# The add of the query's rotation on GpSimd in three slots of an attention and mixture-of-experts kernel

## The diff under test

In slots 0, 1 and 2 the add of the query's rotation for pair s + 3 leaves DVE's order, and POOL does it ahead of its sine product of the key. POOL's `rotate` existed already and waits for the cosine product and the sine product of the same tile. All other slots stay.

```diff
+        def pool_adds(s):
+
+            return 0 <= s <= 2
+
...
                     pool.wait_ge(xn_ok, 2 * NT)
+                if pool_adds(s):
+                    rotate(s + 3, 0)
                 sin_product(s + 3, 1)
...
                 pt_parts(s, 3)
                 row_max(s + 2, 3)
-                rotate(s + 3, 0)
+                if not pool_adds(s):
+                    rotate(s + 3, 0)
                 cos_product(s + 3, 1)
                 gate_h(f)
                 gate_up(f)
```

## What the kernel has to compute

```python
xn = _layernorm(x)
q = xn @ wq; c_kv = xn @ w_down; k, v = split(c_kv @ w_up)
q, k = rope(q), rope(k)        # r1 = x1*cos - x2*sin ; r2 = x1*sin + x2*cos
attn = softmax(causal(q @ k.T * scale)); a = (attn @ v) @ wo
s = sigmoid(xn @ gate_w.T); top_scores, top_idx = top_k(s, 2)   # the routing
routed = sum over the two chosen experts of weight * w2(silu(w1 xn) * (w3 xn))
shared = sw2(silu(sw1 xn) * (sw3 xn))
out = x + a + routed + shared
```

## The kernel as it stood

| what | value |
|---|---|
| time, median of 3 runs (lowest to highest) | 727.55 us (727.2 to 729.07) |
| profiled execution: its own time, its span | 727.86 us, 724.6 us |
| granted PE clock, mean share of full speed | 0.995 |
| busy share PE / PEld / DVE / ACT / POOL | 96% / 86% / 87% / 83% / 76% |
| chain that ended last: PE / DVE / ACT / POOL | 83% / 8% / 4% / 1% |
| 128x512 add of the rotation on DVE (L1353), on POOL (L1046), median of one | 687 ns, 1294 ns |
| POOL idle ahead of its sine products put down to DVE's add (whole span) | 82.4 us, 51 times |

### One profiled run, no edit

How to read it: one execution, slowest core, us unless ns; L and a number is a source line. 1 busy time by engine, 2 the same in 40 slices (tenths; PEclk the granted TensorE clock), 3 DMA queues, 4 the chain that set the end, 5 groups by cost and what they waited for, 6 DMA issues and landing times.

```text
span 724.6 us, 15679 instructions
## 1 busy us (share of the span) xinstructions
PE 693.2 (96%) x4530; PEld 624.3 (86%) x4530; DVE 629.8 (87%) x1754; ACT 604.2 (83%) x1512; POOL 550.1 (76%) x511
## 2 busy tenths in 40 slices
PE   5598989999999999999999999999999999999996
PEld 4487878888888999999999999999999999998885
DVE  6677999999998889889888988988898898889985
ACT  4467687888888899899989889988998999889983
POOL 3654576878875779888888788888798788888891
PEclk9899999999999999999999999999999999999999
DMA  9553523434335465656457555655656564522103
GB/s 292 185 178 99 170 72 117 163 127 128 116 125 164 123 163 128 196 140 164 118 142 208 132 151 137 185 150 134 163 129 195 141 166 116 133 43 66 60 1 116
DMA packets 65556, 100.28 MB, mean 138 GB/s; under 512 B 9697, under 2 KB 38977, under 8 KB 65473
## 3 DMA queue, kind: packets, MB, share of 16 engines
q1 hardware_dynamic: 58032, 89.70, 40.1%
q0 software_dynamic: 7152, 9.34, 7.8%
q10 hardware_dynamic: 288, 0.26, 0.1%
HBM read 70.50 MB, written 28.78 MB: 137 GB/s over the span
## 4 chain that ended last, share of the span: by engine, by line
PE 83%; DVE 8%; ACT 4%; issue 3%; POOL 1%; DMA 0%; DVEq 0%; ACTq 0%; POOLq 0%
PE qk_proj L474 16%; PE u_acc L474 15%; PE scores L474 15%; PE out_acc L474 12%; PE ffn L474 10%; PE probs_t L580 8%; PE ffn L661 2%; ACT swapped L836 1%; PE ffn L635 1%; DVE rot L1346 1%; DVE acc L1401 1%; PE out_acc L481 1%; DVE bn L1171 1%; ACT split L828 1%; PE ffn L683 1%
## 5 line engine op out<-in xcount | busy, mean ns | idle before, releaser
L1038 POOL TENSOR_TENSOR swapped<-swapped,sin_t 128x512 f32<-128x512 f32 x128 | 167.8, 1311 | 113.6 <-DVE rot L1353 82.4
L1053 POOL TENSOR_TENSOR qk_lo<-rot,qk_hi 128x512 fp32r<-128x512 f32 x128 | 164.6, 1296 | 9.9 <-ACT qk_hi L845 8.0
L1377 DVE TENSOR_TENSOR pt_lo<-probs_t,pt_hi 128x512 fp32r<-128x512 f32 x238 | 117.6, 494 | 47.5 <-ACT pt_hi L867 47.0
L836 ACT ACTIVATE swapped<-qk_proj 64x512 f32<-64x512 f32 x256 | 152.0, 594 | 8.2 <-PE qk_proj L474 3.6
L856 ACT ACTIVATE probs<-scores,nbias 128x512 f32<-128x512 f32 (+3 forms) x256 | 134.8, 527 | 22.4 <-DVE nbias L1362 19.9
L867 ACT ACTIVATE pt_hi<-probs_t 128x512 fp32r<-128x512 f32 x238 | 105.0, 441 | 30.4 <-PE probs_t L580 18.3
L1362 DVE CUSTOM_DVE_ANT_0 scores<-scores,mask 128x512 f32<-128x512 f32 (+3 forms) x256 | 125.4, 490 | 4.4 <-PE scores L474 2.2
L1401 DVE SCALAR_TENSOR_TENSOR acc<-out_acc,rsum,acc 128x256 f32<-128x256 f32 x256 | 111.2, 476 | 6.2 <-PE out_acc L474 4.2
L580 PE MATMUL probs_t<-ident,probs 128*128 128x128 f32 x604 | 105.5, 273 | 3.2 <-DVE pt_lo L1377 3.0
L1346 DVE TENSOR_TENSOR rot<-qk_proj,cos_t 128x512 f32<-128x512 f32 x128 | 87.5, 684 | 11.4 <-ACT swapped L836 10.7
L474 PE MATMUL scores<-qk_hi 128*128 128x512 f32 (+3 forms) x256 | 93.6, 365 | 1.4 <-ACT probs L856 1.1
(11 more groups left out here) (191 smaller groups left out, 1920.9 us busy)
## 6 DMA issues: line engine op xcount, KB each, us to landing
wt<-expert_parts SPq DMA_DIRECT2D x39, 704.0 KB, 4.5
wt<-expert_parts SPq DMA_DIRECT2D x39, 512.0 KB
raw_a<-in_attn SPq DMA_DIRECT2D x8, 768.0 KB, 5.2
xs_sorted<-u_lo SPq DMA_DIRECT2D x3, 1677.0 KB, 7.9
xs<-xs_sorted SPq DMA_DIRECT2D x39, 129.0 KB, 2.5
expert_parts<-split SPq DMA_DIRECT2D x8, 352.0 KB, 2.4
expert_parts<-raw_f SPq DMA_DIRECT2D x8, 352.0 KB, 2.3
ys_tokens<-mask SPq DMA_DIRECT2D x1, 2176.0 KB, 9.4
```

Source lines behind the costliest of these rows:

```text
L836: last = ac.activation(swapped[64 * half:64 * half + 64, which, :], qk_bank[64 - 64 * half:128 - 64 * half, :], ACT.Copy)
L1038: pool.tensor_tensor(swapped[:, which, :], swapped[:, which, :], sin_t[:, :], ALU.mult).then_inc(sinm_ok[which], 1)
L1053: pool.tensor_tensor(qk_lo[:, m % 2, which, :], rot[:, which, :], f32(qk_hi[:, m % 2, which, :]), ALU.subtract).then_inc(rlo_ok[which], 1)
L1377: ve.tensor_tensor(pt_lo[:, c], turn_bank(m, j)[:, 0:n], f32(pt_hi[:, c]), ALU.subtract).then_inc(ptlo_ok, 1)
```

## Measured

Change in run time: +0.8%.

The changed kernel takes 733.79 us (median of 6 runs, 732.34 to 734.46) against 727.84 us for the kernel before (6 runs, 727.20 to 729.07). The ratio is 1.008, with a 95% interval of 1.0069 to 1.009: 5.0 to 6.6 us slower. The forecast was 727.3 us, range 726.0 to 728.6, with a chance of 0.05 for slower by over 0.3%.

What follows compares the result with a forecast made beforehand. It took DVE's routing chain and what follows, with gated also waiting for ACT's tanh, to set slots 0 to 2. Gains of 0.15 us at gated and perhaps 0.1 from the key summed to 0.1 to 0.3: 727.3 us, range 726.0 to 728.6.

Steps and rivals of the forecast that it cites:

- the routing chain on DVE bounds these slots: Slots 0 to 2: DVE's routing chain runs ahead of row_max, so DVE and what follows it set the slot.
- DVE's add lies inside a wait that ACT imposes: Before gated, slots 0 to 2: gated also needs ACT's tanh; dropping the 0.6 us add gains at most 0.05 us each.
- can do the add in that time, so 1.3 us there costs nothing: POOL ahead of the key's sine product: idle for 6.11 us, so its 1.3 us add is free.
- the key's add would start some 1.5 us earlier: Key's rotation: add waits only for the cosine product, starting 1.5 us earlier; perhaps 0.1 us in all remains.
- The way to slower that was named: Key's chain, all three slots: POOL's add (1.3 us against 0.6) delays it, 2.1 us, 729.6 us; chance of slower 0.05.

## Looking back

### Why the prediction was wrong

The main cause: POOL's operations, which read SBUF, ran beside the routing's small DVE operations, and those with two inputs in SBUF waited inside their own duration until POOL's operation was over. In the changed kernel six operations (five with two tensors from SBUF, and a tensor_scalar) grew from between 0.18 and 0.29 us to between 0.71 and 1.38, and the routing from 11.19 to 15.78 us: 4.59 us of a measured loss of 5.95 (733.79 against 727.84), on the chain that sets these slots. Two needless POOL adds at the same places, with nothing of the rotation changed, cost 5.95 us as well (733.90 against 727.95); four fills of 0.53 us a slot in the adds' stead, which read no SBUF, cost 0.8 (728.77). The Trainium skill states this in "SBUF — State Buffer", section "Who interferes with whom": a DVE instruction with two SBUF inputs contends with a GpSimd instruction that reads SBUF, not with one that only writes it; and issue order decides which of the two blocks. The traces agree: an operation of 0.29 us took 1.19 beside POOL's add and 0.29 beside fills, and where DVE's operation began first POOL's was the longer one (1.38 us instead of 1.28). The Trainium skill also says there that a tensor_scalar can contend and that a tensor_reduce never does on Trainium2; the traces agree here too, with a tensor_scalar at 1.26 us where a fill follows POOL's sine product against 0.80 beside the sine product alone, and a tensor_reduce at 0.29 us beside an add as without it.

Point by point:

- That the routing chain on DVE bounds these slots was right, and it is why the loss is not hidden. With POOL's sine product alone made early, the routing grew by 2.64 us and slot 3 began 2.63 us later (3.00 us, of which 0.37 was there before slot 0).
- That DVE's add lies inside a wait that ACT imposes, so that its 0.6 us would not come back, was right: without it DVE idles 0.51 us ahead of `gated`, for `th`, in slots 0, 1 and 2. What the missing add gives back by itself was not measured.
- That POOL, idle for 6.11 us ahead of the key's sine product, "can do the add in that time, so 1.3 us there costs nothing", is the step that failed. The time was free on POOL but not on DVE. The wait for the query's add had kept POOL still while DVE ran the routing; the change filled that time twice, since the sine product came early with the add (their shares, each measured alone: 2.19 us for the add, 2.64 for the sine product).
- That the key's add would start some 1.5 us earlier did not come about: it waits for DVE's cosine product, which stands behind the stretched chain (2.09 us of POOL's idle time in slot 0). Counted from the slot's start it came 0.85 us earlier in slot 0, 0.48 later in slot 1 and 0.28 earlier in slot 2. With the stretches inside these slots (0.65, 1.99 and 1.23 us) taken off, it is 1.5 us earlier in each, so the size was right and the stretch is what was left out.
- The way to slower that was named, POOL's longer add on the key's chain at 2.1 us, is not what the change ran into. With POOL held back until the chain was over, where the add does come late, the kernel took 730.18 us against 728.18, with the routing at 11.15 us. There POOL's late work lies on the chain that ended last, so the 2.0 us may be that mechanism's; nothing else was varied to show it.

The trace of before had the sign. Of its 128x128 operations in the routing two were long (timeline of DVE, then of POOL, before):

```profile
60.20 0.80 DVE L1256 TENSOR_SCALAR ysb<-mask 128x128 f32<-128x128 f32 x1
...
63.17 0.22 DVE L1268 TENSOR_SCALAR ysb<-ysb 128x128 f32<-128x128 f32 x1
...
86.70 0.78 DVE L1310 TENSOR_TENSOR ysb<-ysb,steps_r 128x128 f32<-128x128 f32 x1
```

```profile
59.64 1.28 POOL L1038 TENSOR_TENSOR swapped<-swapped,sin_t 128x512 f32<-128x512 f32 x1 [1.30 <-ACT swapped L836]
...
85.47 1.85 POOL L995 TENSOR_TENSOR wa_lo<-raw_a,wa_hi 128x768 fp32r<-128x768 f32 x1
```

Those of like shape took 0.22 and 0.29 us, and the two long ones end at 61.00 and 87.48, 0.08 and 0.16 us behind POOL's operations (60.92 and 87.32). DVE's large operations beside POOL, which take one input from PSUM, were not stretched (0.68 us for the cosine product of slot 0 beside POOL's sine product before the change, and 0.68 with POOL idle after it), so they give no sign of it.

What stays open: in the changed kernel's profiled execution a further 1.5 us went where PE's granted clock averaged 0.57 for 4 us, most of it at the lower of its two levels (1.2 GHz), after PE had been idle for 1.48 us behind the stretched chain. With the needless adds PE was idle for 1.44 us at the same place and its clock stayed at the upper level there. Between 60 and 104 us the clock fell in the profiled execution of each of the four kernels with stretched operations (averages over 4 us: 0.57 in the changed kernel, 0.69 with the sine product alone early, 0.57 with the add alone early, 0.60 with the needless adds) and in none of the three without (the kernel before, POOL held back until the chain was over, the fills). So the fall goes with the stretches, but its place and its price differ from kernel to kernel. That the stretched chain brings it was only argued, from one profiled execution of each kernel, and of the 5.95 us some 1.4 are not shown to have one cause.

### What to carry to other kernels

An idle stretch of POOL is not free if the work moved there reads SBUF and DVE at that time runs operations with two inputs in SBUF, however small, and is the bottleneck: a POOL operation of 1.3 us can add nearly its whole length to a DVE operation of 0.2 (0.18 to 1.28 us at most here). Before moving work to POOL, list what DVE runs beside its new place, and look in the trace for operations that are longer than others of the same shape and end just behind a POOL operation. A wait that seems to hold POOL back without need may be what keeps the two apart: taking it away here, with nothing else changed, cost 3.3 us (the sine product alone early, 731.50 us against 728.18).

### What the runs showed of the hardware that was not expected

- A blocked DVE operation shows as busy, not as idle: no wait in the trace is put down to POOL for it, and DVE's busy time grew by 2.6 us (629.8 to 632.4) although it had three adds less.
- It matters what POOL's operation does: beside adds a 128x128 tensor_tensor took 1.18 and 1.31 us, beside fills 0.29, while a tensor_scalar rose from 0.80 us beside POOL's sine product alone to 1.26 where a fill followed it.
- Where DVE's operation began first, POOL's was the longer one, by less: in the changed kernel the sine product took 1.38 us in slot 0 instead of 1.28 (it began at 65.27, beside a DVE operation from 65.21 to 65.50), and the add 1.35 in slot 2.
- PE's clock fell at different places in different kernels' executions (0.57 from 96 to 100 us in the changed kernel, 0.60 from 64 to 68 with the needless adds, 1.00 throughout both with the fills).
